# A graph network on eight cores: order 0 of the node-weight convolution computed apart from orders 1 and 2

## The edit

The weights of order 0 and the embedding are loaded behind x and ahead of the adjacency; those of orders 1 and 2 stay behind it. TensorE makes the order 0 products by themselves: three parts before the first adjacency chunk, then one in front of each of the next five chunks. VectorE, ScalarE and GpSimd weigh and sum them as they do the later parts, into the same tile; VectorE adds x to it, and the bias product to that. The later parts sum orders 1 and 2 alone. On GpSimd the order 0 products stand in front of the copies into the pick tile and of the bias blocks.

```diff
             def _(sp):
                 sp.dma_start(xn, x.rearrange("p (c f) -> p c f", f=F)).then_inc(x_loaded, 16)
+                weights = weight.rearrange("i t o d -> i t (o d)")
+                sp.dma_start(w_raw[:, 0:1, :], weights[:, 0:1, :]).then_inc(first_w_loaded, 16)
+                sp.dma_start(emb_sb[:, :, :], emb.rearrange("p (c d) -> p c d", d=D)).then_inc(first_w_loaded, 16)
                 for c in range(NC):
                     sp.dma_start(k.at[:, c, :], adjT[c * P:(c + 1) * P, :]).then_inc(adj_loaded[c], 16)
...
-                sp.dma_start(w_raw[:, :, :], weight.rearrange("i t o d -> i t (o d)")).then_inc(w_loaded, 16)
-                sp.dma_start(emb_sb[:, :, :], emb.rearrange("p (c d) -> p c d", d=D)).then_inc(w_loaded, 16)
+                sp.dma_start(w_raw[:, 1:K, :], weights[:, 1:K, :]).then_inc(w_loaded, 16)
...
             def _(pool):
...
+                pool.wait_ge(first_w_loaded, 32)
+                for n in range(NF):
+                    pool.wait_ge(first_y_copied, n + 1)
+                    if n >= 2:
+                        pool.wait_ge(first_odd_summed, n - 1)
+                    nc.gpsimd.tensor_tensor(weighted_odd[n % 2][:, :, :], copied[n % 2][:, :, :], emb_sb[:, 2 * first_parts[n][0] + 1, :].unsqueeze(1).broadcast_to([P, OH, D]), ALU.mult).then_inc(first_odd_weighted, 1)
                 pool.wait_ge(const_ready, 1)
                 for n in range(PICKS):
...
             def _(pe):
...
+                for n in range(3):
+                    first_products(n)
                 for c in range(NC):
+                    if 3 + c < NF:
+                        first_products(3 + c)
                     pe.wait_ge(adj_loaded[c], 16)
                     last = diffuse(nc, k, xn, prod[0], range(c, c + 1))
...
                 for n in range(CH):
-                    times_weights(n, (0, 1))
+                    times_weights(n, (1,))
...
-                    times_weights(n, range(K)).then_inc(y_ready, 1)
+                    times_weights(n, range(1, K)).then_inc(y_ready, 1)
...
             def _(act):
...
+                for n in range(NF):
+                    act.wait_ge(first_y_ready, n + 1)
+                    if n >= 2:
+                        act.wait_ge(first_odd_weighted, n - 1)
+                    nc.scalar.activation(copied[n % 2][:, :, :], first_bank(n, 1).rearrange("p (o d) -> p o d", d=D), ACT.Copy).then_inc(first_y_copied, 1)
...
             def _(dve):
...
+                for n in range(NF):
+                    j = first_parts[n][0]
+                    dve.wait_ge(first_y_ready, n + 1)
+                    if n >= 2:
+                        dve.wait_ge(first_summed, n - 1)
+                    nc.vector.tensor_tensor(weighted[n % 2][:, :, :], first_bank(n, 0).rearrange("p (o d) -> p o d", d=D), emb_sb[:, 2 * j, :].unsqueeze(1).broadcast_to([P, OH, D]), ALU.mult).then_inc(first_y_read, 1)
+                    dve.wait_ge(first_y_read, n + 1)
+                    nc.vector.reduce_sum(summed[:, 2 * j, first_rows(n)], weighted[n % 2][:, :, :], axis=AX_X).then_inc(first_summed, 1)
+                    if n >= 1:
+                        sum_first_odd(n - 1)
                 dve.wait_ge(cheb1_turned, 1)
                 nc.vector.tensor_copy(rows(cheb1[:, G:NC, :]), k.pair[:, 512:512 + Q]).then_inc(cheb1_dve, 1)
+                sum_first_odd(NF - 1)
+                dve.wait_ge(first_summed, NF)
+                dve.wait_ge(first_odd_summed, NF)
+                nc.vector.tensor_tensor(rows(summed[:, :, :]), rows(summed[:, :, :]), rows(xn), ALU.add).then_inc(first_added, 1)
                 dve.wait_ge(nbias_ready, 1)
-                nc.vector.tensor_tensor(rows(x_biased[:, :, :]), rows(xn), k.wide[1][:, 0:NC * O], ALU.add).then_inc(bias_added, 1)
+                dve.wait_ge(first_added, 1)
+                nc.vector.tensor_tensor(rows(x_biased[:, :, :]), rows(summed[:, :, :]), k.wide[1][:, 0:NC * O], ALU.add).then_inc(bias_added, 1)
```

More of the change, by code:

```diff
@@ L85, in node_weight_convolution @@
         x_biased = sb("x_biased", [P, NC, F])
-        x_loaded, bias_loaded, w_loaded, bias_spread = sem("x_loaded"), sem("bias_loaded"), sem("w_loaded"), sem("bias_spread")
+        x_loaded, bias_loaded, w_loaded, bias_spread, first_w_loaded = sem("x_loaded"), sem("bias_loaded"), sem("w_loaded"), sem("bias_spread"), sem("first_w_loaded")
+        first_y_ready, first_y_read, first_y_copied, first_odd_weighted, first_odd_summed, first_summed, first_added = (
+            sem(n) for n in ("first_y_ready", "first_y_read", "first_y_copied", "first_odd_weighted", "first_odd_summed", "first_summed", "first_added"))
+        first_parts = [(j, col * 512, (col + 1) * 512) for j in range(G) for col in range(CH)]
+        NF = len(first_parts)
         adj_loaded = [sem(f"adj_loaded{c}") for c in range(NC)]
@@ L96, in node_weight_convolution @@
         prod = [k.bank_u, k.bank_m]
+        first_bank = lambda n, t: (k.pair, k.wide[1], k.wide[0])[n % 3][:, t * 512:(t + 1) * 512]
+        first_rows = lambda n: slice(first_parts[n][1] // D, first_parts[n][2] // D)
         y = [[k.wide[0], k.wide[1]], [k.pair, k.spare]]
@@ L133, in _ @@
                                         base=D - 1, pattern=[[D, NC], [0, O]], channel_multiplier=-1).then_inc(bias_spread, 1)
-                pool.wait_ge(w_loaded, 16 * 2)
+                pool.wait_ge(first_odd_summed, NF)
                 for n in range(LAST_PART - 1):
@@ L148, in times_weights, with first_products @@
                             last = nc.tensor.matmul(part_bank(n, t), turned_orders[i][half_rows(t), j * P:(j + 1) * P], w_raw[half_rows(t), i, lo:hi],
-                                                    start=i == 0, stop=i == K - 1)
+                                                    start=i == 1, stop=i == K - 1)
                     return last
+                def first_products(n):
+                    j, lo, hi = first_parts[n]
+                    if n >= 3:
+                        pe.wait_ge(first_y_read, n - 2)
+                        pe.wait_ge(first_y_copied, n - 2)
+                    if n == 2:
+                        pe.wait_ge(xT_act, 1)
+                        pe.wait_ge(xT_dve, 1)
+                    for t in range(2):
+                        last = nc.tensor.matmul(first_bank(n, t), turned_orders[0][half_rows(t), j * P:(j + 1) * P], w_raw[half_rows(t), 0, lo:hi], start=True, stop=True)
+                    last.then_inc(first_y_ready, 1)
                 pe.wait_ge(ident_ready, 1)
@@ L156, in _ @@
                 last.then_inc(x_turned, 1)
+                pe.wait_ge(first_w_loaded, 32)
+                pe.wait_ge(xT_act, 1)
+                pe.wait_ge(xT_dve, 1)
+                for n in range(3):
+                    first_products(n)
                 for c in range(NC):
+                    if 3 + c < NF:
+                        first_products(3 + c)
                     pe.wait_ge(adj_loaded[c], 16)
@@ L160, in _ @@
                     if c >= NC - 2:
-                        keep_busy(nc, k, 3, k.pair)
+                        keep_busy(nc, k, 3, k.bank_m)
                 last.then_inc(prod_ready, 1)
                 pe.wait_ge(cheb1T_ready, 1)
+                pe.wait_ge(first_y_read, NF)
+                pe.wait_ge(first_y_copied, NF)
                 for j in range(G):
@@ L173, in _ @@
                 diffuse(nc, k, cheb1, prod[1], range(NC)).then_inc(prod_ready, 1)
-                pe.wait_ge(w_loaded, 16 * 2)
-                pe.wait_ge(xT_act, 1)
-                pe.wait_ge(xT_dve, 1)
+                pe.wait_ge(w_loaded, 16)
                 pe.wait_ge(bias_added, 1)
                 for n in range(CH):
-                    times_weights(n, (0, 1))
+                    times_weights(n, (1,))
                 pe.wait_ge(cheb2T_ready, 1)
@@ L204, in _ @@
                         act.wait_ge(odd_weighted, n - 1)
+                    else:
+                        act.wait_ge(first_odd_weighted, NF)
                     nc.scalar.activation(copied[n % 2][:, :, :], part_bank(n, 1).rearrange("p (o d) -> p o d", d=D), ACT.Copy).then_inc(y_copied, 1)
@@ L215, in _, with sum_first_odd @@
                 nc.vector.tensor_copy(turned_orders[0][:, Q:2 * Q], k.wide[0][:, 512:512 + Q]).then_inc(xT_dve, 1)
+                def sum_first_odd(n):
+                    dve.wait_ge(first_odd_weighted, n + 1)
+                    nc.vector.reduce_sum(summed[:, 2 * first_parts[n][0] + 1, first_rows(n)], weighted_odd[n % 2][:, :, :], axis=AX_X).then_inc(first_odd_summed, 1)
+                dve.wait_ge(first_w_loaded, 32)
+                for n in range(NF):
[8 more added lines that the diff above has]
+                        sum_first_odd(n - 1)
                 dve.wait_ge(cheb1_turned, 1)
                 nc.vector.tensor_copy(rows(cheb1[:, G:NC, :]), k.pair[:, 512:512 + Q]).then_inc(cheb1_dve, 1)
+                sum_first_odd(NF - 1)
+                dve.wait_ge(first_summed, NF)
```

(5 more changed lines are left out.)

## What the kernel has to compute

```
# x (8, 1024, 64), A = adj (1024, 1024), embedding (1024, 16), weight (16, 3, 64, 64), bias (16, 64)
w = einsum('nd,dkio->nkio', embedding, weight)
b = einsum('nd,do->no', embedding, bias)
As = [eye(N), A, 2 A A - eye(N)]                    # K = 3 orders
x_g = einsum('knm,bmc->bnkc', stack(As), x)
x = layernorm(x + einsum('bnki,nkio->bno', x_g, w) + b)
# then relu diffusion, graph attention and hypergraph attention, each with a layer norm
```

## Where the time went without the edit

| what | value |
|---|---|
| time, median of 3 runs | 457.45 us (456.44 to 458.12) |
| the profiled execution | 456.3 us |
| span of its slowest core (core 3) | 454.5 us, others from 451.3 us |
| share of the span, PE / DVE / ACT / POOL | 85% / 81% / 62% / 23% |
| stretch 14 to 24 us: PE busy, granted clock, transfers | 9.64 us, 0.83, 330 GB/s |
| stretch 24 to 34 us | 10.00 us, 1.00, 124 GB/s |
| stretch 34 to 48 us: PE busy, DVE busy, granted clock | 14.00 us, 9.10 us, 0.92 |
| stretch 48 to 52 us | 4.00 us, 2.79 us, 1.00 |

### One profiled run, no edit

How to read it: one execution, slowest core, us unless ns; L and a number is a source line. 1 busy time by engine, 2 the same in 40 slices (tenths; PEclk the granted TensorE clock), 3 DMA queues, 4 the chain that set the end, 5 groups by cost and what they waited for, 6 DMA issues and landing times. The chain is left out here.

```text
span 454.5 us, 7909 instructions; the slowest of 8 cores (451.3 to 454.5 us)
## 1 busy us (share of the span) xinstructions
PE 384.6 (85%) x3088; PEld 189.8 (42%) x3088; DVE 369.8 (81%) x544; ACT 280.3 (62%) x441; POOL 103.7 (23%) x77
## 2 busy tenths in 40 slices
PE   4799979867898999999999999977878987878680
PEld 1244644723453555454545545633563422223130
DVE  0016886499999999999999999459677999999975
ACT  1002120448787878788787888426735798899922
POOL 4104300100000101010100101000000498999920
PEclk9899999999999999999999999997999999999995
DMA  8965800040000000000000000000005000000001
GB/s 213 323 135 143 291 6 1 15 172 0 1 2 1 1 1 1 2 1 1 1 1 1 3 1 1 1 0 1 2 0 186 1 1 0 1 1 0 0 0 25
DMA packets 12036, 17.55 MB, mean 39 GB/s; under 512 B 7008, under 2 KB 8544, under 8 KB 11872
## 3 DMA queue, kind: packets, MB, share of 16 engines
q1 hardware_dynamic: 12000, 17.05, 12.2%
HBM read 16.78 MB, written 0.26 MB: 37 GB/s over the span
## 5 line engine op out<-in xcount | busy, mean ns | idle before, releaser
L746 ACT ACTIVATE l_probs<-l_probs,l_neg_max 128x1024 f32<-128x1024 f32 x72 | 83.2, 1155 | 25.4 <-DVE l_neg_max L853 25.4
L841 DVE TENSOR_TENSOR l_scaled_scores<-wide,adj_rows 128x1024 f32<-128x1024 f32 x72 | 87.7, 1218 | 5.0 <-PE wide L518 4.6
L756 ACT ACTIVATE l_probs_t<-pair 128x512 f32<-128x512 f32 x140 | 75.6, 594 | 22.5 <-PE pair L532 22.4
L853 DVE CUSTOM_DVE_ANT_0 l_probs<-l_scaled_scores,l_probs 128x1024 f32<-128x1024 f32 x72 | 87.4, 1214 | 0.1
L518 PE MATMUL wide<-l_keys,l_xt 64*128 64x512 f32 x256 | 69.0, 615 | 0.3 <-DVE l_scaled_scores L841 0.3
L532 PEld LDWEIGHTS pair<-ident,l_probs 64*128 64x128 f32 x1136 | 42.2, 141 | 58.6 <-issue 49.8
L532 PE MATMUL pair<-ident,l_probs 64*128 64x64 f32 x1136 | 51.4, 231 | 17.9 <-ACT l_probs_t L756 12.1
L546 PE MATMUL spare<-l_probs_t,xn 128*64 128x256 f32 x480 | 58.4, 385 | 0.0
L848 DVE TENSOR_SCALAR l_probs<-l_scaled_scores 128x1024 f32<-128x1024 f32 x72 | 49.1, 682 | 0.1
L546 PEld LDWEIGHTS spare<-l_probs_t,xn 128*64 128x64 f32 x480 | 31.8, 136 | 30.3 <-ACT l_probs_t L756 8.3
L1383 DVE SCALAR_TENSOR_TENSOR adj_rows<-wide,l_agg_f,l_beta 128x1024 f32<-128x1024 f32 x32 | 40.8, 1276 | 1.9 <-PE wide L1156 1.0
(11 more groups left out here) (315 smaller groups left out, 544.9 us busy)
## 6 DMA issues: line engine op xcount, KB each, us to landing
adjT<-in_adjT SPq DMA_DIRECT2D x8, 512.0 KB, 13.1
adj_rows<-in_adj SPq DMA_DIRECT2D x8, 512.0 KB, 10.7
adjT_early<-in_adjT SPq DMA_DIRECT2D x1, 2048.0 KB, 9.2
l_adjT_late<-in_adjT SPq DMA_DIRECT2D x1, 2048.0 KB, 10.2
l_w_raw<-in_weight SPq DMA_DIRECT2D x1, 1536.0 KB, 15.8
l_whT<-in_WhT SPq DMA_DIRECT2D x2, 256.0 KB, 17.8
l_wh<-in_Wh SPq DMA_DIRECT2D x2, 256.0 KB, 5.9
xn<-in_x SPq DMA_DIRECT2D x1, 256.0 KB, 3.0
```

The lines of the kernel that those rows point to most:

```text
L746: nc.scalar.activation(a.probs[q % RING][:, :], a.probs[q % RING][:, :], ACT.Exp, bias=a.neg_max[:, col:col + 1], scale=-1.0, accum_out=a. ...
L756: nc.scalar.activation(a.probs_t[n % 2][:, :, turned_columns(c, t)], half_of(k.pair, t).rearrange("p (m n) -> p m n", n=F), ACT.Copy).then ...
L841: nc.vector.tensor_tensor(by_parity(a.scaled_scores[q % 2][:, :]), by_parity(k.wide[q % 2][:, :]), adj_by_parity(q % NC), ALU.mult).then_i ...
L853: nc.vector.tensor_tensor_reduce(out=a.probs[q % RING][:, :], in0=a.scaled_scores[q % 2][:, :], in1=a.probs[q % RING][:, :], scale=-1.0, s ...
```

## Expected

The prediction took the convolution as bounded by the adjacency's transfer, then TensorE, with VectorE setting the spacing after the change. A gain of 5.7 us less a 4.7 us later second diffusion left 1.0 us gained: 456.5 us, range 453.4 to 460.2.

## Measured

Slower: a run takes 0.84% more time than it did.

The changed kernel takes 460.4 us (median of 9 runs, 459.18 to 463.49) against 456.73 us for the kernel before beside it: ratio 1.0084, 95% interval 1.0062 to 1.0106. It is slower by 0.8%, or 3.8 us.

The account below looks back on a forecast made before the run.

Parts of the forecast that it names:

- What bounds the stretch of the convolution: Convolution: adjacency transfer first, then TensorE with 12 matmuls per part; without order 0, VectorE sets the spacing, 1.92 us.
- a gain of 5.7 us: Convolution: 1.7 us from eight order 0 products ahead of the first finished part, plus 4.0 us from VectorE's spacing.
- eight matmuls stay under 1.92 us at either pace seen: Convolution's later parts: TensorE's eight matmuls per part take less than VectorE's 1.92 us, so VectorE sets the spacing.
- The second diffusion then starts near 29.3 rather than 24.64, 4.7 us later.: Before the second diffusion: GpSimd's products, casts and bias blocks end near 28.3; the delay includes 1.8 us of transfers.
- a gain of 1.0 us: Whole kernel: net of 5.7 us gained in the convolution and 4.7 us lost before the second diffusion; 456.5 us.
- this chain and its price as the largest term: GpSimd's queue: eight products ahead of four casts (3.99 us) and bias blocks (1.3 us), for which TensorE waits.
- The strongest way to a slower kernel: Before the second diffusion: TensorE idles over 2 us and its clock falls, adding 3.9 us, 460.4 us; no separate chance.

## Review

### Why the prediction was wrong

**What bounds the stretch of the convolution: right, but its gain was sized on a slowed row.** The forecast was that without order 0 VectorE's 1.92 us for a part takes over from TensorE, 12.9 us from the first part to the eighth instead of 16.9, and with the eight products ahead of the first part a gain of 5.7 us. In the changed kernel it is 12.8 to 12.9 us on seven of eight cores. The 16.9, though, was measured while the granted clock was 0.81 for part of the stretch (a part then took 3.15 us, otherwise 2.57); with the transfers alone moved, at a clock of 1.00, the same convolution took 15.7. So the gain at full clock is 1.7 + 2.9 = 4.6 us. In time, with order 0 left out of the kernel before and nothing put in its place, it was 5.2 us (4.6 to 5.9; ratio 0.9885). The forecast also held that eight matmuls stay under 1.92 us at either pace seen; at a clock of 0.81 they took 2.10 us on core 7 of the changed kernel, which cost that core 0.7 us.

**What fails is one step: "The second diffusion then starts near 29.3 rather than 24.64, 4.7 us later."** It starts 8.2 us later in the median core, 30.7 instead of 22.5. That term of the sum was 3.5 us too small, and with the 1.1 us of the clock (below) this turns a gain of 1.0 us into a loss. The 3.5 us come from both ends. The starting point, 24.64, was that of the slowest core of the one profile, the only one of eight above 23.3: its first diffusion had waited 5.7 us in all for chunks, and its granted clock stood at 0.50 from 16 to 18 us. The other seven began at 22.0 to 23.3. That is 2.1 us. The end point was 1.4 us short. The forecast gave GpSimd's eight products 15.4 us from the landing of the weights (7.6) to the end of the last one (22.9), eight times VectorE's pace. It took 16.8 us on the usual core (16.6 to 18.5), from a landing at 6.3 to 8.4, because nothing was reckoned for the first part to reach GpSimd: on core 0 the weights landed at 8.01, the first four matmuls took 2.08 us instead of the 1.13 that later ones take, and GpSimd began at 10.88. The bias blocks ended at 28.9 to 31.8 us, not at 28.3. Slowest core against slowest gives the same shift: the two last to start in the changed kernel did so at 32.6 and 33.0, 8.0 and 8.4 us behind 24.64.

**The main cause is the work of order 0 put in front of the second diffusion, in two queues that run in program order.** One part is GpSimd's casts, 3.99 us, which used to run in its empty first microseconds and now stand behind the eight products and ahead of the bias blocks for which TensorE waits 1.0 to 2.9 us. With the casts alone put back in front, the kernel took 1.0012 times the time before (0.9998 to 1.0026), where the changed kernel took 1.0084, and 1.0107 when run again. By the difference of these ratios, which come from separate comparisons, not all on one chip, the casts cost 3.3 to 4.3 us. The forecast had this chain and its price as the largest term. By the Trainium skill, "Perfetto Trace Analysis", section "Tensor Engine Instruction (MATMUL, LD_WEIGHTS)", GpSimd's queue is strictly in order; the trace agrees, as the casts, whose input was ready at 1.8 us, started only at 24.76.

The other part, TensorE's own products, has no term in the forecast's sum: the load window was to take them for nothing. It lay hidden behind the first part, and shows once that is gone. On core 0 the engine had no idle time from 8.01 to 28.04 us and reached the last chunk at 25.61. With the casts in front and five of the eight parts made on 64 of 512 columns, the copy of order 1 began 3.4 us earlier in the median core, 23.0 instead of 26.4 us, with the same transfers, and the kernel took 1.8 us less, held back by the next wait. How much the products cost in all can be estimated if the parts add: the kernel before without order 0 is 5.2 us faster, the transfers put in front alone cost 1.2 us (ratio 1.0027), so the kernel with the casts in front should be 4.0 us faster than before and is 0.5 us slower. Some 4.6 us, give or take 1, stand for making and adding order 0 in the load window. By the timelines it is less: the second diffusion starts 3.4 us later than with the transfers alone moved.

**The strongest way to a slower kernel: it came, at a smaller size.** The forecast gave 460.4 us for a clock that falls during the wait, at 3.9 us. The clock did fall, to 0.50 of full speed (1.2 of 2.4 GHz), on three of eight cores in the second profile of the changed kernel, all with waits of 2.85 us or more, and there the second diffusion took 8.78 us instead of 7.09. In the first profile it fell on two cores, one of them the slowest, whose bias product and second diffusion together took 1.6 us longer. Filling the wait with six idle matmuls took that away on all cores, and the time fell by 1.1 us (1.0107 to 1.0083). So 3.9 was over twice the size; that the time met 460.4 is luck, the sum of other terms. The Trainium skill, "TensorE: Matmul & The Clock Gate", section "What's actually happening", says that an idle array is throttled to 1.2 GHz and activity releases it; these rows agree.

**What stays open.** The casts cost 2.2 us by the median core's start of the second diffusion and about 1.1 by the clock, 3.3 together; the second run of the changed kernel gives 4.3. The loss itself was 0.8% at first and 1.1% when run again. The kernel before was slowed in the convolution by the clock of 0.81 in its one profile, by 1.2 to 2.2 us, and the changed kernel by 0.7 at most. That would make the first ratio the smaller one, and over the whole program the mean granted clock was 0.974 in that profile against 0.980 in 32 later runs of the same kernel on two chips; but no run tests it. Also open is why the median core takes 0.8 us more behind the layer in both profiles of the changed kernel. A single profile of eight cores with starts that spread over 2 to 3 us isn't closer than that to the time of the slowest core over many runs; differences of 1 us are not assigned.

### What to carry to other kernels

A window in which a transfer sets the pace is empty on an engine only for the idle time that its rows show; here TensorE had 5.7 us on the slowest core and was given 11.1 us. Work put into an engine's queue delays all that stands behind it, so look for small things with early inputs and late readers (four casts, two bias blocks) and keep them in front. Take the start of a stage from all cores, and don't mix a start read on the slowest core, whose rows hold the disturbance that made it slowest, with an end reckoned for an undisturbed one. Before a pace is taken from a row, look at the granted clock of that stretch: 16.9 us here were 15.7 at full clock.

### What the runs showed of the hardware

- Alternating two tile shapes costs TensorE. On core 0 of the changed kernel four matmuls of a chunk of the first diffusion take 1.01 us from start to start when an order 0 part (64 rows of the array) stands between them and the next chunk (14.75 - 13.74, and 16.82 - 15.81). Three chunks in a row take 0.91 each (24.74 - 22.02), and 32 such matmuls in one run 7.02 us, 0.88 for four. Even an order 0 part of 64 columns takes 0.39 us. The Trainium skill, "TensorEngine Tiling (Array Packing)", section "Key Properties", says that a change of tiling mode drains the engine; the rows agree in that each change costs time, and don't show how.
- The first four order 0 matmuls took 2.08 us on all eight cores of all five profiles that have them, behind a wait of 0.69 us as behind one of 4.12 us; ahead of them the engine had run four transposes. The pace stayed low for a stretch that differed: the next eight took 2.43 us on one core and 3.62 on another, both of the kernel with the casts in front. The granted clock of the profile read 1.00 in those microseconds, so here the matmuls' own durations show the slow pace and the clock column doesn't.
- In the two profiles of the changed kernel, four cores waited 2.85 or 2.86 us before the second diffusion, and on all four the granted clock fell to 0.50 behind the wait. The other twelve waited 1.02 to 2.75 us, and it fell on one of them, behind a wait of 1.78 us; its bias product took 2.04 us instead of 1.10.
- The granted clock can stand at 0.81 for many microseconds, and on all eight cores at once. In the profile of the kernel before it did so from about 39 us, with TensorE busy since 24.64 on core 3, and a part of 12 matmuls took 3.15 us instead of 2.57. The changed kernel's first profile has it too, where on seven of eight cores the first to the eighth part still took 12.8 or 12.9 us. In the first 70 us of the six later profiles, from two chips, it doesn't occur.
